# Two-layer cross-attention transformer: score maxima turned by VectorE in 32-blocks, shifts in crossed halves, reciprocal moved between two maxima

## What was changed

The maxima of a visit's two samples and two heads now go to the first columns of 32-wide blocks. VectorE transposes these 32 x 32 blocks and multiplies the result with a mask (`block_of`), which places the blocks for a product of 64 rows; TensorE's turning and ScalarE's copy of the rows go away. Each row half of this tile holds the maxima of half of the queries for both heads, so each shift becomes two products per row half: one into the other head's bank (crossed), which starts the bank ahead of the scores, and one into its own head's bank, which closes it. ScalarE copies the sums from PSUM to SBUF, and VectorE inverts this copy. On VectorE the reciprocal moves from behind the low parts to between the two maxima of the following round.

```diff
-        ident_r = sb("ident_r", [P, P], F32R)
         ones = sb("ones", [P, 32])
-        pick = sb("pick", [P, 2, P], F32R)
-        neg_wide = sb("neg_wide", [P, seq_tiles, head_dim + 2], F32R)
-        max_rows = sb("max_rows", [P, seq], F32R)
+        sel = sb("sel", [P, 2, 32])
+        pick = sb("pick", [P, 4, P], F32R)
+        block_of = sb("block_of", [P, 2])
+        neg_wide = sb("neg_wide", [P, seq_tiles, 32])
+        neg_turned = sb("neg_turned", [P, seq_tiles, 32])
+        max_rows = sb("max_rows", [P, seq_tiles, 2, 32], F32R)
+        sums_sb = sb("sums_sb", [P, 2 * P])
...
-            pool.memset(max_rows[:].bitcast(F32), 0.0).then_inc(rows_ready, 1)
+            pool.memset(block_of[:], 0.0).then_inc(sel_made, 1)
             pool.wait_ge(ident_ready, 1)
-            pool.tensor_copy(ident_r[:], ident[:]).then_inc(ident_ready, 1)
-            for r in range(2):
-                rows_of = [ident[:, 64 * hh + r:64 * hh + r + 1].broadcast_to([P, P]) for hh in range(2)]
-                pool.tensor_tensor(pick[:, r, :], rows_of[0], rows_of[1], ALU.add).then_inc(rows_ready, 1)
+            pool.tensor_tensor(sel[:], ident[:, 0:64].rearrange("p (a j) -> p a j", j=32),
+                               ident[:, 64:128].rearrange("p (a j) -> p a j", j=32), ALU.add).then_inc(sel_made, 1)
+            pool.wait_ge(sel_made, 2)
+            for a in range(4):
+                pool.memset(block_of[32 * a:32 * (a + 1), a % 2:a % 2 + 1], 1.0).then_inc(rows_ready, 1)
+            marks = [sel[:, a, 0:4, None].broadcast_to([P, 4, P]) for a in range(2)]
+            pool.wait_ge(rows_ready, 5)
+            pool.tensor_tensor(pick[:], marks[0], marks[1], ALU.add).then_inc(rows_ready, 1)
...
-                                                 start=(kt == 0 and part == 0), stop=False, skip_group_check=True)
+                                                 start=False, stop=False, skip_group_check=True)
                 return m
 
-            def turn_maxima(n, c, to):
-
-                pe.wait_ge(maxed, step_n(n, 2 * c + 2))
-                for s in range(seq_tiles):
-                    m = nc.tensor.matmul(to[0:head_dim + 2, s * P:(s + 1) * P],
-                                         neg_wide[:, s, :], ident_r[:], start=True, stop=True, skip_group_check=True)
-                m.then_inc(rows_turned, 1)
-
-            def shift(n, b):
-
-                for hh in range(2):
-                    to = score_t_of(b, hh).rearrange("p (k q) -> p k q", q=seq)
-                    rows = max_rows[heads_of(hh), None, :].broadcast_to([head_dim, seq_tiles, seq])
-                    m = nc.tensor.matmul(to, pick[heads_of(hh), b % 2, :], rows,
-                                         start=False, stop=True, skip_group_check=True)
-                m.then_inc(shifted, 1)
+            def shift(n, b, crossed):
+
+                to = [score_t_of(b, hh).rearrange("p (k s a q) -> p k s (a q)", k=seq_tiles, s=seq_tiles, a=2)
+                      for hh in range(2)]
+                for rows in range(2):
+                    hh = 1 - rows if crossed else rows
+                    at = heads_of(rows)
+                    moving = max_rows[at].rearrange("p s a q -> p s (a q)")
+                    m = nc.tensor.matmul(to[hh][:, :, :, 64 * rows:64 * (rows + 1)], pick[at, (b % 2) * 2 + hh, :],
+                                         moving[:, None].broadcast_to([head_dim, seq_tiles, seq_tiles, 64]),
+                                         start=crossed, stop=not crossed, skip_group_check=True)
+                m.then_inc(crossing_done if crossed else shifted, 1)
...
             def score_visit(n, c, after, values=None):
 
                 opening, late = values is not None and c == 0, values is not None and c == 1
-                closing = after is None
-                if not (closing or opening or late):
-                    score_rows(*after)
-                if not opening:
-                    pe.wait_ge(exped, step_n(n, 2 * c) - 1)
-                if not (opening or closing):
-                    if not late:
-                        pe.wait_ge(rows_out, visit_n(n, c) + 1)
-                    pe.wait_ge(qk_lo_out, proj_n(n, 2 * c + 4))
-                else:
-                    pe.wait_ge(qk_lo_out, proj_n(n, 2 * c + 2))
+                pe.wait_ge(rows_out, visit_n(n, c) + 1)
                 if opening:
-                    pe.wait_ge(qk_lo_out, proj_n(n, 4))
-                    turn_maxima(n, c, pv_bank)
                     for j in (v_chunks - 4, v_chunks - 3):
                         pe.wait_ge(*v_out_by(values, j))
+                    pe.wait_ge(qk_lo_out, proj_n(n, 2))
+                else:
+                    pe.wait_ge(exped, step_n(n, 2 * c))
+                    pe.wait_ge(qk_lo_out, proj_n(n, 2 * c + (4 if after is not None else 2)))
+                if values is None:
+                    pe.wait_ge(sums_out, visit_n(n, c) - 1)
+                shift(n, 2 * c, True)
+                if not opening:
+                    shift(n, 2 * c + 1, True)
+                if not late and after is not None:
+                    score_rows(*after)
+                pe.wait_ge(crossing_done, step_n(n, 2 * c) + 1)
                 score_keys(n, 2 * c)
-                if opening:
-                    score_rows(*after)
-                if opening or late or closing:
-                    pe.wait_ge(rows_out, visit_n(n, c) + 1)
-                shift(n, 2 * c)
-                if late:
-                    score_rows(*after)
-                if not opening:
-                    pe.wait_ge(exped, step_n(n, 2 * c))
-                if values is None:
-                    pe.wait_ge(inverted, visit_n(n, c) - 1)
                 if opening:
                     for j in (v_chunks - 2, v_chunks - 1):
                         pe.wait_ge(*v_out_by(values, j))
+                    shift(n, 2 * c + 1, True)
+                shift(n, 2 * c, False)
+                if late:
+                    score_rows(*after)
+                pe.wait_ge(crossing_done, step_n(n, 2 * c) + 2)
                 score_keys(n, 2 * c + 1)
-                shift(n, 2 * c + 1)
+                shift(n, 2 * c + 1, False)
                 if after is not None:
                     score_rows(after[0], after[1] + 1)
 
-            def project_visit(kind, n, c):
-
+            def project_visit(kind, n, c, opening):
+
+                if opening:
+                    pe.wait_ge(qk_lo_out, proj_n(n, 4))
                 project_qk(kind, n + 1, 2 * c)
                 pe.wait_ge(exped, step_n(n, 2 * c) + 1)
                 project_qk(kind, n + 1, 2 * c + 1)
...
 
                 if closing:
                     if c == 0:
-                        pe.wait_ge(inverted, visit_n(n, c))
+                        pe.wait_ge(sums_out, visit_n(n, c))
                     sum_keys(n, c, proj_bank)
...
-                project_visit(kind, n, c)
-                turn_maxima(*((n, 1) if c == 0 else (n + 1, 0)),
-                            pv_bank if values is not None and c == 0 else score_t_bank[0])
+                project_visit(kind, n, c, values is not None and c == 0)
                 if values is None or c == 1:
...
                 weigh_visit(last - 1, 1, closing=True)
-                pe.wait_ge(exped, step_n(last, 2))
-                turn_maxima(last, 1, score_t_bank[3])
                 score_visit(last, 1, None)
                 weigh_visit(last, 0, closing=True)
                 pe.wait_ge(wo_loaded, (n + 1) * 128)
                 project_out(L, kind, 0, range(0, pairs // 2))
-                pe.wait_ge(inverted, visit_n(last, 0) + 1)
                 sum_keys(last, 1)
...
-            def maxima_out(n, c, turned):
-                act.wait_ge(rows_turned, visit_n(n, c) + 1)
-                nc.scalar.activation(max_rows[0:head_dim + 2, :], turned[0:head_dim + 2, 0:seq],
-                                     ACT.Copy).then_inc(rows_out, 1)
+            def copy_sums(n, c, sums=score_t_bank[2], first=False):
+                v = visit_n(n, c)
+                act.wait_ge(sum_made, v + 1)
+                if not first:
+                    act.wait_ge(inverted, v)
+                nc.scalar.activation(sums_sb[:], sums[:, 0:2 * P], ACT.Copy).then_inc(sums_out, 1)
 
             def heads_out(n, i, c):
                 act.wait_ge(pv_made, visit_n(n, c) + 2)
...
                 if projects:
                     qk_high(n + 1, 2 * c)
                     qk_high(n + 1, 2 * c + 1)
-                    maxima_out(*((n, 1) if c == 0 else (n + 1, 0)),
-                               score_t_bank[0] if weighed else pv_bank)
-                if not projects and c == 0:
-                    maxima_out(n, 1, score_t_bank[3])
+                if weighed:
+                    copy_sums(*((n, 0) if c == 1 else (n - 1, 1)), score_t_bank[2] if projects else proj_bank,
+                              first and n == 0)
...
             def maxima(n, b):
```

(69 more changed lines are left out.)

## The program it belongs to

```python
def _attention(x, cond, wq, wk, wv, wo, bo):
    q = (x @ wq).reshape(B, Sq, N_HEADS, D_HEAD)      # k, v: the same from cond
    attn = jnp.einsum('bqhd,bkhd->bhqk', q, k) * D_HEAD ** -0.5
    attn = jax.nn.softmax(attn, axis=-1)
    out = jnp.einsum('bhqk,bkhd->bqhd', attn, v).reshape(B, Sq, N_HEADS * D_HEAD)
    return out @ wo + bo

h = _layernorm(x, g1, b1); x = _attention(h, h, ...) + x
h = _layernorm(x, g2, b2); x = _attention(h, cond, ...) + x
h = _layernorm(x, g3, b3); a, gate = jnp.split(h @ w_ff1 + b_ff1, 2, axis=-1)
x = a * jax.nn.gelu(gate, approximate=False) @ w_ff2 + b_ff2 + x
```

## Baseline

| what | value |
|---|---|
| time, median of 3 runs | 602.88 us (602.85 to 603.08) |
| the profiled execution's own time | 603.22 us |
| its span | 601.4 us |
| granted TensorE clock, mean | 0.999 |
| PE busy | 581.4 us (97%) |
| PEld (weight load) busy | 455.9 us (76%) |
| DVE (VectorE) busy | 438.2 us (73%) |
| ACT (ScalarE) busy | 319.4 us (53%) |
| POOL (GpSimd) busy | 333.6 us (55%) |
| chain that ended last, by engine | PE 91%, DVE 6%, ACT 1%, DMA 1%, issue 1% |

### One profiled run, no edit

The page is one execution under the profiler, slowest core; times in us unless marked ns, Lnnn a source line. Parts: engine busy times, 40 slices in busy tenths (PEclk is TensorE's granted clock), DMA queues, the critical chain, the costliest instruction groups (busy, mean ns, idle before and its releaser), DMA issues.

```text
span 601.4 us, 17540 instructions
## 1 busy us (share of the span) xinstructions
PE 581.4 (97%) x6877; PEld 455.9 (76%) x6877; DVE 438.2 (73%) x666; ACT 319.4 (53%) x481; POOL 333.6 (55%) x405
## 2 busy tenths in 40 slices
PE   5989999999989999999998999999998999999997
PEld 3767777779767777779877777777886777777886
DVE  6767887855777888754876888788466788878473
ACT  2656656641656656641465665665255665565242
POOL 5346766783266775684122567777624566766430
PEclk9999999999999999999999999999999999999999
DMA  5002322230002311241000132223200131121201
GB/s 193 1 3 68 84 72 62 52 110 19 1 1 64 87 47 38 48 120 27 1 2 1 32 90 68 68 58 95 58 2 1 26 82 38 36 50 40 56 1 36
DMA packets 33397, 29.10 MB, mean 48 GB/s; under 512 B 6384, under 2 KB 29936, under 8 KB 33328
## 3 DMA queue, kind: packets, MB, share of 16 engines
q1 hardware_dynamic: 32064, 27.28, 17.0%
q10 hardware_dynamic: 1184, 0.41, 0.3%
q0 software_dynamic: 80, 0.39, 0.2%
HBM read 10.76 MB, written 0.52 MB: 19 GB/s over the span
## 4 chain that ended last, share of the span: by engine, by line
PE 91%; DVE 6%; ACT 1%; DMA 1%; issue 1%
PE pv L601 18%; PE score_t L559 15%; PE score L681 10%; PE score_t L475 9%; PE score L544 7%; PE proj L475 7%; PE score_t L587 5%; PE score_t L480 5%; PE score_t L577 5%; PE proj L480 3%; DVE neg_wide L1077 2%; PE score_t L568 1%; PE proj L810 1%; PE pv L810 1%; PE score L475 1%; PE score L490 1%
## 5 line engine op out<-in xcount | busy, mean ns | idle before, releaser
L412 POOL TENSOR_TENSOR key_sum<-probs_t 128x512 f32<-128x512 f32 x128 | 163.1, 1286 | 112.5 <-ACT probs_t L880 112.5
L1077 DVE TENSOR_REDUCE neg_wide<-score 128x4 fp32r<-128x1024 f32 x128 | 154.7, 1208 | 62.9 <-PE score L544 62.9
L880 ACT ACTIVATE probs_t<-score_t 128x1024 f32<-128x1024 f32 x128 | 125.7, 1024 | 45.6 <-PE score_t L577 45.6
L601 PE MATMUL pv<-probs_t,v_sb 128*32 128x256 f32 x2048 | 122.3, 379 | 0.0
L1085 DVE RECIPROCAL inv_rows<-score_t 128x256 f32<-128x256 f32 x56 | 97.9, 1748 | 17.3 <-PE score_t L587 17.3
L891 ACT ACTIVATE heads_t<-pv 128x512 f32 (+1 forms) x64 | 38.2, 597 | 134.5 <-PE pv L601 134.5
L422 POOL TENSOR_TENSOR heads_t<-heads_t,inv_wide 128x512 f32 (+1 forms) x64 | 82.2, 1284 | 25.3 <-ACT heads_t L891 11.4
L601 PEld LDWEIGHTS pv<-probs_t,v_sb 128*32 128x32 f32 x2048 | 64.9, 110 | 33.4
L559 PE MATMUL score_t<-q_hi,k_lo 64*128 64x256 f32 x512 | 74.4, 283 | 5.5 <-DVE k_lo L1068 5.5
L559 PE MATMUL score_t<-q_hi,k_hi 64*128 64x256 f32 x512 | 73.5, 279 | 0.0
L559 PE MATMUL score_t<-q_lo,k_hi 64*128 64x256 f32 x512 | 73.3, 278 | 0.0
(11 more groups left out here) (137 smaller groups left out, 930.4 us busy)
## 6 DMA issues: line engine op xcount, KB each, us to landing
inv_wide<-inv_rows SPq DMA_DIRECT2D x256, 64.0 KB, 2.0
wq_raw<-in_wq_dram SPq DMA_DIRECT2D x8, 256.0 KB, 3.5
wo_sb<-in_wo_dram SPq DMA_DIRECT2D x32, 64.0 KB, 2.1
wv_raw<-in_wv_self_dram SPq DMA_DIRECT2D x4, 256.0 KB, 4.3
wk_raw<-in_wk_self_dram SPq DMA_DIRECT2D x4, 256.0 KB, 4.8
w_up_raw<-in_w_up_dram SPq DMA_DIRECT2D x4, 256.0 KB, 2.9
wv_raw<-in_wv_cross_dram SPq DMA_DIRECT2D x4, 192.0 KB, 2.6
wk_raw<-in_wk_cross_dram SPq DMA_DIRECT2D x4, 192.0 KB, 2.8
```

The costliest lines, as they stand in the source:

```text
L412: pool.tensor_tensor(key_sum[:, b], p[:, :, 0, :], p[:, :, 1, :], ALU.add).then_inc(key_summed, 1)
L601: m = nc.tensor.matmul(pv_bank[32 * j:32 * (j + 1), r * seq:(r + 1) * seq], v_sb[:, b * seq_tiles + kt, at:at + 32], probs_t[:, b, hh, kt, :],
L880: nc.scalar.activation(probs_t[:, b].rearrange("p h k q -> p (h k q)"), score_t[:, (b % 2) * 1024:(b % 2 + 1) * 1024], ACT.Exp).then_inc(e ...
L1077: nc.vector.tensor_reduce(to, score[:].rearrange("p (h s k) -> p h s k", h=2, k=seq), AX.X, ALU.max, negate=True).then_inc(maxed, 1)
```

## Timing with the edit

Change in run time: +5.2%.

The changed kernel took 634.5 us (632.0 to 635.5) against 602.87 us: a ratio of 1.0518, 95% interval 1.0486 to 1.0551. It is slower by 31.6 us, as forecast in direction, but far above the range of 597 to 616 us.

The account below looks back on a forecast made before the run. TensorE bounded inner visits at 6.60 us; VectorE's new loop of 6.71 us would take over. About +6 us for 48 inner visits and some -2 us for first and last pairs gave 607 us, range 597 to 616.

Parts of the forecast that it names:

- the first and last pairs: Attention's first and last pairs, without VectorE's loop: give back about 0.2 us a visit less new waits, some -2 us.
- the turning product's removal: Inner visits on TensorE: about 0.2 us of the 6.60 us period goes, so TensorE alone would need about 6.4 us.
- a loop through the reciprocal: Inner visits: the next visit cannot open before VectorE's last low part; the reciprocal now stands in front of the low parts.
- The loop takes 6.71 us: Inner visits: 0.25 + 0.51 + 5.55 + 0.40 = 6.71 us, more than 6.60; 48 visits cost about +6 us.
- crossings and scores: Loop's start on TensorE: crossings, half of two overlapping 0.41 us shifts, about 0.25 us; scores 0.51 us.
- The five old operations: VectorE's part of the loop: maxima 1.21, reciprocal 1.75, maxima 1.21, two low parts of 0.69 us; 5.55 us together.
- the term of 0.40 us: VectorE's new transposition and masking in the loop: 0.5 us together, less 0.1 for overlaps between neighbours.
- The way to the other side: Inner visits: new operations and gaps cost only 0.2 us, the 64 turnings' 0.2 us are saved whole, 590 us; faster 0.25.

## Review

### Why the prediction had the direction right and the size wrong

The main cause: the change put two things of VectorE onto the path that TensorE waits for, a reciprocal of 1.74 us and a multiplication of two SBUF tiles that waits for GpSimd. With the reciprocal behind the low parts, and the multiplication replaced by a one-input operation that leaves the mask out, the kernel took 597.6 us. With only the reciprocal in the new place it took 618.4 us (+20.8), with only the two-input multiplication 627.3 us (+29.7), with both, as the change has it, 634.5 us (+36.9). Together the two cost less than the sum of their single costs: each delay moves VectorE against GpSimd, and so changes what the multiplication meets. With the reciprocal in its new place 56 of 64 multiplications met a GpSimd operation, most of them near its end (mean 0.53 us); with it behind the low parts only 33 did, most of them right at its start (mean 0.79 us). The rest of the change is worth -5.4 us against the 603.0 us measured beside it. TensorE's clock has a part of a few us in these costs, as told below at the first and last pairs.

Point by point:

- *TensorE bounds the kernel before, and the turning product's removal would bring a visit to about 6.4 us.* Right in kind: free of VectorE, TensorE's visit takes 6.47 us instead of 6.57 to 6.60. The gain was 0.1 us, half of the 0.2 us forecast. The turning's slot was sized rightly, 0.22 us from its start to that of the sums of keys. But with both delays gone the sums start 0.32 us behind the start of the last projection product, where the turning had started 0.24 us behind it. Crossed and straight shifts and the opening scores together took the 0.81 us that the old shifts and the opening scores took. First the kernel before, then the one with both delays gone:

```profile
249.09 0.40 PE L480 MATMUL score_t<-ctx_lo,wp_hi 96*128 96x512 f32 x1
249.33 0.29 PE L568 MATMUL score_t<-ident_r,neg_wide 128*66 128x128 f32 x2
249.55 0.65 PE L587 MATMUL score_t<-key_sum,ones 128*32 128x128 f32 x16
```

```profile
246.44 0.39 PE L489 MATMUL score_t<-ctx_lo,wp_hi 96*128 96x512 f32 x1
246.76 0.64 PE L592 MATMUL score_t<-key_sum,ones 128*32 128x128 f32 x16
```

- *VectorE closes a loop through the reciprocal, because the next opening waits for the last low part.* Right. The changed kernel's trace shows TensorE idle for some 0.4 to 0.6 us ahead of each inner opening, until that low part is out, and inverting a quarter less shortened the kernel by 12.9 us.
- *The loop takes 6.71 us, 0.11 us more than a visit before.* Too short: inner visits took 7.05 us. Of the terms, 0.76 us for crossings and scores measured 0.78. The five old operations, put at 5.55 us, measured 5.28 start to start plus about 0.25 us from the end of the last low part to TensorE's next matmul, which the sum had left out; that the two errors cancel is luck. The failed step is the term of 0.40 us for transposition and multiplication. It measured 0.72 us in a typical visit: 0.28 for the transposition and 0.44 for the multiplication, which took some 0.2 us start to start where GpSimd was idle. The forecast sized it from the smallest operations of the kernel before, 0.19 us as the mean of a group, and did not ask where the two inputs lie or what GpSimd does then. That group already held the wait: 35 of its 36 rows took 0.16 us, and one took 1.13 us beside a subtraction on GpSimd. The wait is not the whole miss: with the one-input operation, and the reciprocal still in its new place, inner visits took 6.8 us and the kernel 618.4, above the range too.
- *The first and last pairs give back 2 us.* Wrong in sign. The two profiled spans differ by 32.0 us. Eleven intervals between weighings in each of the four attentions, 0.46 us longer on average, make 20.4 us of it; the other 11.7 us lie at the ends. The last three intervals alone cost 0.9 to 3.1 us per attention, 8.6 us in all. There the multiplication met GpSimd's split of the next value weights in three of the four (1.0 to 1.1 us long), and in both self-attentions TensorE waited 1.35 to 1.4 us ahead of the last sums of keys, which it had not done before. With the one-input operation these three intervals cost 0.8 us more than before, and with the reciprocal moved too nothing more. At the first pairs the clock comes in. TensorE waited 2.0 us there for a low part of the keys, where it had waited 1.4, and in two of the four attentions its granted clock then fell to 1.2 GHz for about 3.4 us (here 0.51 of full speed from 36.5 to 40.0 us, though it was busy throughout):

```profile
35.98 0.51 PE L581 MATMUL score_t<-max_rows,pick 64*128 64x256 f32 x4 [2.03 <-DVE k_lo L1065]
```

```profile
core 0: us, PE busy (x) PEld busy (x) DVE busy (x) ACT busy (x) POOL busy (x), PEclk, DMA share, GB/s
33.00:36.50 3.50, 1.47 (x11) 0.84 (x9) 2.77 (x5) 1.20 (x2) 1.49 (x2) 1.00 0.00 0
36.50:40.00 3.50, 3.50 (x34) 3.38 (x34) 1.23 (x1) 1.02 (x1) 0.68 (x1) 0.51 0.00 0
```

The one execution of the changed kernel with a granted clock of 1.0 took 632.0 us, the three at 0.989 to 0.995 took 633.8 to 635.5. So the clock has a part of some 2 to 3 us in the slowdown, by estimate from these four. Whether the longer wait makes it fall is not shown: behind the same wait it stayed up in the two other attentions.

- *The way to the other side: VectorE's loop stays under TensorE's, at 590 us.* This did not happen: even with the one-input operation, the loop with the reciprocal in it took 6.8 us. VectorE stayed under TensorE only once the reciprocal was moved out too, at 597.6 us.

A second theory fell on the way: that the reciprocal's place alone explains the slowdown. With the reciprocal moved back, 600 to 606 us were expected and 627.3 us came. Every second visit ran at 6.46 us, the others at 7.45 us, because there the multiplication took 1.37 us instead of 0.29.

That the multiplication's excess is a wait for GpSimd is shown by its ends, about 0.15 us behind the GpSimd operation that ran at its start in 54 of 56 cases, and by the one-input replacement: same output shape, a GpSimd operation at its start in as many cases, 0.28 to 0.29 us in all 64 instances, 16.1 us off the kernel. The Trainium skill states in "SBUF — State Buffer", section "Who interferes with whom", that a VectorE instruction with two SBUF inputs contends with a GpSimd instruction that reads SBUF, and that one with at most one SBUF input outside the 2-port modes does not. This case's traces agree on both: the multiplication ended about 0.15 us behind the GpSimd operation that was running, and the transposition (0.24 to 0.25 us), the reciprocal out of SBUF (1.74 to 1.75 us) and the one-input reduction (0.28 to 0.29 us) kept their lengths.

Still open: why, without the turning product, the sums of keys start 0.08 us later behind the last projection than the turning did. No run isolated it.

### What to carry to other kernels

When work moves to an engine with spare time, draw the loop of waits from the opening of one round to the next and see whether the moved work falls into it; a busy share of 73% says nothing on that. Then ask of each new VectorE operation whether it reads two SBUF tiles while GpSimd is at work, and price it by what GpSimd may have running, up to its longest operation. One SBUF tile does not always spare the wait: the layer norm's scaling, a tensor-scalar operation, has such rows too, shown below. If the times of rounds alternate, compare the same instruction in a short and a long round: here one row told the cause.

### What the runs showed of the hardware that was not expected

A wait for GpSimd does not show as idle time of VectorE, nor in the list of waits: the row of the waiting instruction grows. The same 128x128 multiplication had rows from 0.29 to 1.49 us over all runs. The kernel before already had such rows. Two of them are operations on four elements per partition, and one scales one tile by two values per partition. On VectorE:

```profile
11.47 1.13 DVE L1011 TENSOR_TENSOR newton<-half_root,rstd 128x4 f32<-128x4 f32 x1
...
142.46 0.16 DVE L1011 TENSOR_TENSOR newton<-half_root,rstd 128x4 f32<-128x4 f32 x1
142.66 1.15 DVE L1015 SCALAR_TENSOR_TENSOR half_root<-newton,half_root 128x4 f32<-128x4 f32 x1
...
572.85 1.35 DVE L1023 TENSOR_SCALAR xn<-x_sb,mean_var,rstd 128x128 f32<-128x128 f32 x1
```

and on GpSimd beside it:

```profile
11.29 1.28 POOL L364 TENSOR_TENSOR wv_lo<-wv_raw,wv_hi 128x512 fp32r<-128x512 f32 x1
...
142.52 1.27 POOL L422 TENSOR_TENSOR heads_t<-heads_t,inv_wide 128x512 f32<-128x512 f32 x1 [3.82 <-ACT heads_t L891]
...
572.85 1.27 POOL L422 TENSOR_TENSOR heads_t<-heads_t,inv_wide 128x512 f32<-128x512 f32 x1 [6.82 <-DMA inv_wide<-inv_rows]
```

The two small operations, which mostly took 0.15 to 0.17 us, ended at 12.60 and 143.81, just behind GpSimd's at 12.57 and 143.79. The scaling, mostly 0.34 us, ended at 574.20, behind GpSimd's at 574.12. A group whose mean stands well above that of its like is worth opening row by row before its mean is used as a price.
